# Projecting q and k ahead of the head loop of the non-causal attention layers

## The edit

In the two non-causal layers q and k of all 16 heads are projected in the prelude, two heads to one matmul (128 rows of weights), rounded and subtracted into staging buffers, stored to `qk_dram`, and loaded for each head by six transfers of 64 rows by 4 KB. A head then has 68 pieces (64 for maxima, 4 rows), placed in steps 2 to 31. All of head 0's pieces follow the prelude. The causal layer has a function of its own with the same work as before.

```diff
+        qk_dram = scratch("qk_dram", (2, 2, H * D, T))
...
-            pieces = [("q", 0, 0)] + [("k", c, 0) for c in range(NCH)] + [("q", c, 0) for c in range(1, NCH)]
+            pieces = []
+            for c in range(NCH):
+                pieces += [("max", qb, kc) for qb in range(QB * c, QB * (c + 1)) for kc in range(NCH)]
+                if c >= 1:
+                    pieces.append(("row", c - 1, 0))
+            pieces.append(("row", NCH - 1, 0))
...
+            START = 2
+            at_step = [[p for p in range(NP) if START + p * (ST - START) // NP == i] for i in range(ST)]
+            stage = [(q_a[:, 1], k_a[:, 1]), (fold[:, 0, 0], fold[:, 0, 1]), (fold[:, 1, 0], fold[:, 1, 1]),
+                     tuple(prob[:, 0:2, :].bitcast(F16).rearrange("p b (w t) -> p (b w) t", t=T)[:, k] for k in range(2))]
...
+                    # SyncE
+                    def store_qk(j):
+                        for w in range(2):
+                            g = 2 * j + w
+                            sp.wait_ge(sem["qk_lo"], past["qk_lo"] + NCH * (g + 1))
+                            for part in range(2):
+                                sp.dma_start(qk_dram[w, part, j * P:(j + 1) * P, :], stage[g % 4][part]).then_inc(qk_stored[g % 4], 16)
+                    def load_qk(n):
+                        s = n % 2
+                        rows = slice(n * D, (n + 1) * D)
+                        sp.dma_start(k_a[0:D, s, :], qk_dram[1, 0, rows, :]).then_inc(a_loaded[s], 16)
+                        sp.dma_start(k_a[D:P, s, :], qk_dram[1, 0, rows, :]).then_inc(a_loaded[s], 16)
+                        sp.dma_start(q_a[0:D, s, :], qk_dram[0, 0, rows, :]).then_inc(a_loaded[s], 16)
+                        sp.dma_start(q_a[D:P, s, :], qk_dram[0, 1, rows, :]).then_inc(a_loaded[s], 16)
+                        sp.dma_start(q_b[0:D, s, :], qk_dram[0, 0, rows, :]).then_inc(b_loaded[s], 16)
+                        sp.dma_start(k_b[0:D, s, :], qk_dram[1, 1, rows, :]).then_inc(b_loaded[s], 16)
...
                     for n in range(H):
+                        if 1 <= n < H - 1:
+                            sp.wait_ge(sem["scores_ready"], past["scores_ready"] + n * ST)
+                            load_qk(n + 1)
...
+                    # TensorE
+                    def projections(j):
+                        for w, b in ((0, FQ), (1, FK)):
+                            for c in range(NCH):
+                                u = (2 * j + w) * NCH + c
+                                if u >= 2:
+                                    pe.wait_ge(sem["qk_lo"], past["qk_lo"] + u - 1)
+                                pe.matmul(work[u % 2], w_t[:, b + j, :], xn_t[:, c * QC:(c + 1) * QC],
+                                          start=True, stop=True).then_inc(sem["qk_ready"], 1)
...
+                    # TensorE, before head 0 (ScalarE and VectorE in the same manner)
+                        gates_pe(pe, 0)
+                        gates_pe(pe, 1)
+                        projections(0)
+                        projections(1)
+                        gates_pe(pe, 2)
+                        mix_pe(pe, 0)
+                        mix_pe(pe, 1)
+                        projections(2)
+                        gates_pe(pe, 3)
+                        mix_pe(pe, 2)
+                        mix_pe(pe, 3)
+                        projections(3)
+                        mix_pe(pe, 4)
+                        mix_pe(pe, 5)
+                        projections(4)
+                        projections(5)
+                        mix_pe(pe, 6)
+                        mix_pe(pe, 7)
+                        projections(6)
+                        projections(7)
+                        pe.wait_ge(sem["qk_lo"], past["qk_lo"] + NU)
+                        for p in range(NP):
+                            piece(0, 0, p)
...
+                    # ScalarE, before head 0's copies
+                        for s in range(1, 4):
+                            act.wait_ge(sem[f"qk_stored{s}"], past[f"qk_stored{s}"] + 32 * 4)
```

More of the change, by code:

```diff
@@ L52 @@
 AHEAD = 3
-DIRECT_FROM = 4
 def build(nc, a, out):
@@ L497, in mix_dve, with moves @@
                                       v_st[:, u % 2, g:g + 8, 0, :], ALU.subtract).then_inc(sem["vals_split"], 1)
-            def moves(sp):
+            def moves(sp, store_qk, load_qk):
                 stores = {"pv": [0, 0], "mix": [0, 0]}
@@ L542, in moves @@
                     store_experts(u)
+                store_qk(0)
                 store_mix(0)
@@ L545, in moves @@
                 load(1)
+                for s in range(2):
+                    sp.wait_ge(sem[f"qk_stored{s}"], past[f"qk_stored{s}"] + 32)
+                load_qk(0)
+                store_qk(1)
+                store_mix(1)
                 store_experts(4)
                 store_experts(5)
-                store_mix(1)
                 load(2)
@@ L552, in moves @@
                 store_values(1)
+                store_qk(2)
+                store_mix(2)
                 store_experts(6)
                 store_experts(7)
-                store_mix(2)
                 load(4)
@@ L559, in moves @@
                 store_values(3)
+                store_qk(3)
                 store_mix(3)
@@ L577, in attention, with causal_attention @@
+        def causal_attention(bq, bk, bv):
             steps = []
             for c in range(NCH):
-                for kt in range(0, QB * (c + 1) if causal else NT, 2):
-                    steps.append((c, [(k, max(0, k - QB * c) if causal else 0) for k in (kt, kt + 1)]))
+                for kt in range(0, QB * (c + 1), 2):
+                    steps.append((c, [(k, max(0, k - QB * c)) for k in (kt, kt + 1)]))
             ST = len(steps)
@@ L584, in attention @@
             pieces = [("q", 0, 0)] + [("k", c, 0) for c in range(NCH)] + [("q", c, 0) for c in range(1, NCH)]
-            if not switch:
-                pieces += [("v", 0, 0), ("v", 1, 0)]
+            pieces += [("v", 0, 0), ("v", 1, 0)]
             NG = NT // 2
-            span = [2 * P * (gr + 1) if causal else T for gr in range(NG)]
+            span = [2 * P * (gr + 1) for gr in range(NG)]
             for c in range(NCH):
@@ L598, in attention @@
             NCAST = len(casts)
-            by_act = [p for p, q in enumerate(pieces) if q[0] == "row" or (q[0] == "max" and q[2] < DIRECT_FROM)]
-            by_dve = [p for p, q in enumerate(pieces) if q[0] in "qkv" or (q[0] == "max" and q[2] >= DIRECT_FROM)]
+            by_act = [p for p, q in enumerate(pieces) if q[0] in ("row", "max")]
+            by_dve = [p for p, q in enumerate(pieces) if q[0] in "qkv"]
             NA, ND = len(by_act), len(by_dve)
@@ L606, in attention @@
             max_end_of = {gr: p for p, gr in max_ends.items()}
[L608 to L614, removed]
             folds = []
-            for w in copied:
+            for w in span:
                 f = [w]
@@ L619, in attention @@
                     f.append(f[-1] // 2)
-                folds.append(f if w else [])
-            fold_before = [sum(max(len(f) - 1, 0) for f in folds[:gr]) for gr in range(NG + 1)]
+                folds.append(f)
+            fold_before = [sum(len(f) - 1 for f in folds[:gr]) for gr in range(NG + 1)]
             NF = fold_before[NG]
-            if switch:
-                gates_pe, gates_act, gates_dve, experts_lo, mix_pe, mix_act, mix_dve, moves = switch_prelude()
-            part = [range(NP * k // GATE_PARTS, NP * (k + 1) // GATE_PARTS) for k in range(GATE_PARTS)]
             SPREAD = ST - 3
@@ L631, in attention @@
             at_step[ST - 1].append(NP - 1)
-            WC = 2 if switch else 3
+            WC = 3
             PV_CREDIT, OC_CREDIT, OD_CREDIT = PB, 1, 2
-            first_head, heads = 0, H
             def width(q):
@@ L661, in attention @@
             with nc.Block() as block:
[L663 to L700, removed]
@@ L709, in _ @@
                     pool.wait_ge(sem["consts_set"], past["consts_set"] + 2)
[L710 to L720, removed]
+                    pool.memset(vpack[:, :, :, 2 * D:2 * D + 1], V_SCALE).then_inc(sem["consts_set"], 1)
                 @block.tensor
@@ L748, in piece @@
                             w = width(pieces[p])
-                            diag = causal and kc == i // QB
+                            diag = kc == i // QB
                             mm = pe.matmul(bank[:, 0:w], q_a[:, slot, i * P:(i + 1) * P], k_a[:, slot, kc * QC:kc * QC + w],
@@ L771, in scores @@
                         q = slice(c * QC + b * P, (c + 1) * QC)
-                        diag = causal and kt >= QB * c
+                        diag = kt >= QB * c
                         pe.matmul(dst, k_a[:, slot, kt * P:(kt + 1) * P], q_a[:, slot, q], start=True, stop=False)
@@ L783, in values @@
                         if kk == 0 and i == 0:
[L784 to L787, removed]
+                            pe.wait_ge(sem["v_packed"], past["v_packed"] + n + 1)
```

(167 more changed lines are left out.)

414 lines of the change are left out of this document (374 added, 40 removed).

## The computation

```python
q = einsum('btc,hdc->bhtd', x, Wq)
k = einsum('btc,hdc->bhtd', x, Wk)
gate_v = einsum('btc,hec->bthe', x, Ws)          # top 2 of 8 experts, sigmoid
v = einsum('bthe,bted->bhtd', mix_v, einsum('btc,edc->bted', x, Wv))
probs = softmax(einsum('bhid,bhjd->bhij', q * 64**-0.5, k), axis=-1)
attn = einsum('bhij,bhjd->bihd', probs, v)
# a top-2 mask of the experts and Wo follow
```

## Where the time went without the edit

| what | value |
|---|---|
| time, median of 3 runs | 4562.87 us (4562.35 to 4563.44) |
| the profiled execution | 4566.42 us, span 4564.7 us |
| TensorE matmul busy | 4017.1 us (88%) |
| VectorE busy | 3625.6 us (79%) |
| ScalarE busy | 3383.2 us (74%) |
| mean granted clock of TensorE | 0.944 |
| transfers | 125.90 MB, mean 28 GB/s |

### Its profile

How to read it: one execution, slowest core, us unless ns; L and a number is a source line. 1 busy time by engine, 2 the same in 40 slices (tenths; PEclk the granted TensorE clock), 3 DMA queues, 4 the chain that set the end, 5 groups by cost and what they waited for, 6 DMA issues and landing times. The chain is left out here.

```text
span 4564.7 us, 98619 instructions
## 1 busy us (share of the span) xinstructions
PE 4017.1 (88%) x34827; PEld 2587.9 (57%) x34827; DVE 3625.6 (79%) x5130; ACT 3383.2 (74%) x5614; POOL 69.3 (2%) x47
## 2 busy tenths in 40 slices
PE   4479999999999979999999984599999999999787
PEld 2256666666666656555555662365665665666655
DVE  6768898888888848777777847598888888988655
ACT  4368888888989748777777844498988988988322
POOL 0000000000000000000000000000000000000011
PEclk8689999999999989999999997699999999999888
DMA  3622111111111100000000004511211111111200
GB/s 87 141 62 26 20 21 22 18 21 22 18 21 22 21 19 1 2 2 2 2 2 2 1 33 112 110 20 20 23 20 18 22 20 18 23 19 21 58 1 10
DMA packets 460418, 125.90 MB, mean 28 GB/s; under 512 B 414064, under 2 KB 450032, under 8 KB 459904
## 3 DMA queue, kind: packets, MB, share of 16 engines
q1 hardware_dynamic: 459904, 118.95, 15.1%
HBM read 64.39 MB, written 54.53 MB: 26 GB/s over the span
## 5 line engine op out<-in xcount | busy, mean ns | idle before, releaser
L1043 DVE TENSOR_TENSOR prob<-prob 128x1024 f16<-128x1024 f32 (+2 forms) x1472 | 1724.3, 1215 | 123.2 <-ACT prob L895 94.8
L879 ACT ACTIVATE fold<-psum 128x512 f16<-128x512 f32 (+1 forms) x2688 | 1502.3, 599 | 64.1 <-PE psum L750 19.0
L797 PE MATMUL psum<-vpack,prob 128*128 128x129 f16 x10368 | 1443.0, 221 | 36.9 <-DVE prob L1043 18.0
L799 PE MATMUL psum<-vpack,prob 128*128 128x129 f16 x10368 | 1437.8, 220 | 0.0
L895 ACT ACTIVATE prob<-psum 128x1024 f32<-128x1024 f32 x1216 | 1245.7, 1028 | 50.3 <-PE psum L774 48.4
L797 PEld LDWEIGHTS psum<-vpack,prob 128*128 128x128 bf16 x10368 | 1011.7, 98 | 291.8 <-DVE prob L1043 63.8
L799 PEld LDWEIGHTS psum<-vpack,prob 128*128 128x128 f16 x10368 | 1017.0, 98 | 263.7 <-issue 44.0
L750 PE MATMUL psum<-qkv 128*128 128x512 f16 (+1 forms) x2688 | 1013.9, 379 | 54.7 <-ACT fold L879 23.4
L773 PE MATMUL psum<-qkv 128*128 128x512 f16 (+3 forms) x2688 | 1006.3, 374 | 54.1 <-issue 36.7
L774 PE MATMUL psum<-qkv 65*128 65x512 f16 (+3 forms) x2688 | 1010.6, 376 | 0.0
L1011 DVE TENSOR_TENSOR fold<-fold 128x2048 f16<-128x2048 f16 (+3 forms) x1040 | 764.4, 735 | 73.9 <-ACT fold L879 50.9
(11 more groups left out here) (188 smaller groups left out, 2744.8 us busy)
## 6 DMA issues: line engine op xcount, KB each, us to landing
pv_dram<-arena SPq DMA_DIRECT2D x32, 512.0 KB, 4.1
v_dram<-arena SPq DMA_DIRECT2D x16, 1024.0 KB, 6.6
vpack<-v_dram SPq DMA_DIRECT2D x32, 512.0 KB, 6.9
o_dram<-o_now SPq DMA_DIRECT2D x128, 128.0 KB, 1.9
arena<-o_dram SPq DMA_DIRECT2D x128, 128.0 KB
mix_dram<-shared SPq DMA_DIRECT2D x8, 256.0 KB, 2.3
shared<-mix_dram SPq DMA_DIRECT2D x128, 16.0 KB, 2.8
qkv<-in_L_ffn_TW SPq DMA_DIRECT2D x8, 256.0 KB, 3.8
```

The source lines that it names most:

```text
L797: pe.matmul(o_ps[:, b, 0:2 * D + 1], p_hi(i)[:, cols], v, start=kt == 0 and b % 2 == 0, stop=False, skip_group_check=True)
L799: mm = pe.matmul(o_ps[:, b, 0:2 * D + 1], p_lo(i)[:, cols], v, start=False, stop=end, skip_group_check=True)
L879: act.activation(fold[:, gr % 2, i % 2, kc * QC:kc * QC + w], bank[:, 0:w], ACT.Copy, scale=1.0 / MAX_UNIT).then_inc(sem["work_copied"], 1)
L1043: ins = dve.tensor_tensor(p_lo(i)[:, lo:up], prob[:, i % PB, lo:up], p_hi(i)[:, lo:up], ALU.subtract)
```

## On the chip

The kernel now needs 0.73% more time.

The changed kernel takes 4595.80 us (median of 4 runs, 4592.52 to 4599.64) against 4562.61 us of the kernel before on the same chip: a ratio of 1.0073, 95% interval 1.006 to 1.0085. It is 33 us slower, where 120 us faster was forecast. The profiled execution took 4594.54 us (span 4592.5 us).

What follows compares the result with a forecast made beforehand. TensorE was taken to bound the head loop, near 77 us a head. From 4563 us, 270 saved in the loops and 150 added by longer preludes gave 4443 us, with 8 chances in 10 between 4350 and 4540 us.

Steps and rivals of the forecast that it cites:

- 9 us saved in 15 heads of two layers, 270 us: Head loop, non-causal layers: removing projections, copies and subtractions takes a head from about 86 to 77 us, TensorE still the limit.
- The loads ... should mostly be hidden: Head loop: 1.5 MB a head, issued about 10 us before first use, mostly hidden with transfer engines 0.17 busy.
- The 68 pieces left are spread evenly over 30 steps: Head loop: a head's remaining pieces are levelled over 30 steps, with TensorE staying the limit near 77 us a head.
- Two layers: 150 us: Longer preludes of the two non-causal layers: 62 us for projections plus 13 us for head 0's copies in each.
- The chain of projections: Prelude: 64 projections instead of 8, two buffers deep, 1.1 us each; 56 more cost 62 us.
- Head 0's pieces behind the prelude: Prelude: head 0's 64 copies come after all projections and no longer fill gaps, a guessed 13 us more.
- The slow case: Head held at 83 us, loop gives back only 90 us, prelude costs 85 us a layer: 4643 us; slower 0.15.

## Afterwards

### Why the prediction was wrong

**The main cause of the measured outcome.** Projecting all heads in front adds 53 us to each of the two preludes (+107 us), and the head loops gave back only 41 us each (-82 us) where the removed work is worth 125 in one and 115 in the other. The other 84 and 74 us were lost at the end of a head, to two waits: a stall at the loop's jump back while 2 MB of loads are on their way, and a wait for the last row of maxima. With the loads of q and k taken out of the loop and the last maxima copied in step 28 of a head's 32 instead of step 30, and nothing else, the first layer's loop took 1197.8 us instead of 1281.9, the other's 1206.7 instead of 1280.9, and the kernel 4432 instead of 4596 us.

**"9 us saved in 15 heads of two layers, 270 us": the mechanism was right, the step to the time failed.** The forecast was that TensorE stays the limit at 77 us a head. With the wait for the row of maxima gone and the stall at the jump down from 7.4 to some 3 us a head took 77 us, 8.4 less than before in the first layer and 7.7 in the other. As written the change made it 84 us, where it had been 87 by the same count. The sum took work off the busiest engine, and did not go through the end of a head, where the change also moved a dependence and put a burst of transfers.

**"The loads ... should mostly be hidden": failed, and it was the largest miss.** The forecast looked at when the data were needed and at a transfer share of 0.17, a mean. The data did arrive nearly in time: TensorE waited for q and k 3.8 us in one layer's loop and 8.1 in the other's. But the loads and the values, 2 MB, run just when all engines jump to the top of the loop. There TensorE stood 7.4 us on average instead of 2.5. At the jump at 1046 us it stood 7.7 us, with the transfer engines 0.85 busy, and ScalarE stood 8.2 us ahead of an operation that uses no loaded data. Without the loads the stall was 3.0 us and the kernel took 4531 us; with the loads and no jump it was gone and the kernel took 4486 us; with half of the bytes moved behind the jump it was 5.5 us and the time 4567 us. What waits is the fetch of the instructions after the jump. With the loads, the first 16 KB instruction packet started 4.6 us into the 7.7 us stall at 1046 us, when the transfer engines had been filled by data; without them such a packet started 0.3 us into a stall of 3.1 us. Over the 12 jumps the packet came 50 us later, and the stalls were 53 us longer. That this packet is the one which TensorE stood for is read from its timing: the next matmul followed 1.6 to 1.9 us after its end at every one of these jumps.

The Trainium skill, page "Runtime: NRT & Kernel Launch", section "Instruction fetch mechanics", states that the sequencer fetches blocks of instructions ahead through a DMA queue of its own, and that "Branching breaks sequential prefetch": a taken branch to a target outside the pages held must first wait for a transfer. The traces agree: a stall of 2.5 us on average at the jump in the kernel before, 7.4 us with 2 MB on their way, none with the loop written out.

**"The 68 pieces left are spread evenly over 30 steps": told as a gain, it held a new wait.** Before, the last maxima were copied in step 27 and the row that needs them stood in step 31. Spread to the end, the last copies fall in step 30 and the row in step 31, and VectorE has them folded and reduced 4.1 us after the last copy ends. TensorE stood 2.6 us in each of 15 heads, 39 us a layer. Moving the last maxima back to step 28 ended the wait and made the kernel 51 us faster (4545 us); of the 78 us, 27 returned as waits for the loads (12 us in the two loops before, 39 after). Without the loads the same move was worth 99 us (4531 to 4432 us).

**"Two layers: 150 us" for the longer prelude: too high, and no cause of the miss.** It was 107 us. The chain of projections was priced at 1.1 us each and measured 0.8 to 1.0 (with 8 instead of 64 projections in the kernel without loads, the two preludes were 47 and 55 us shorter, 102 us for 2 x 56 of them, and the time fell from 4531 to 4422 us). Head 0's pieces behind the prelude, priced at 13 us a layer, cost 1 to 7.

**The slow case** (a head held at 83 us by "ScalarE and VectorE, both near 0.9, or late loads", prelude 85 us) had nearly the right length of a head for reasons that the runs rule out: neither engine became the limit, and the data were not late to speak of. It got 4643 us with a prelude priced 32 us a layer too high.

The two waits do not stand alone. From the changed kernel to the one without loads and with the last maxima in step 28, TensorE's waits in the two loops fell by 156 us, of 158 us by which the loops became shorter: the stalls from 88 to 37 us, the row waits from 78 to 0, those for late q and k from 12 to 0, and the small ones for ScalarE and VectorE from 27 to 12. Beside that its matmul-busy time, whose ends the profile models, fell from 2357 to 2344 us, and the granted clock of the loops rose from 0.96 to 0.99: after a 7.7 us stall a scores matmul takes 0.61 us instead of 0.38. What is not settled is the share of the clock. With the last maxima moved alone the busy time rose by 16 us, and with the loop written out it fell by 19 us; no run holds the clock apart.

### What to carry to other kernels

Work taken off the busiest engine is gained only if nothing new waits at the seams: read the last step of an iteration, in order, on every engine, before multiplying a saving by the number of iterations. A jump back of a loop is itself a user of the transfer engines, as the instruction packets at each of the 12 jumps show; a load burst placed "early enough" for its data can still be in the way there, and the mean transfer share says nothing on it. When a tail of slack (here 4 steps between the last maxima and the last row, of which 1 was left) is used up to level the load, the dependence that it covered comes back as a wait, and slack on one wait can hide another, so that two fixes together gave 164 us where one by one they gave 51 and 65.

### What the runs showed of the hardware

TensorE's wait at the jump in the kernel before (340 to 1500 us), then in the changed kernel (360 to 1540 us):

```profile
PE psum L773 <- issue: 15.0, 6, 2.8
```

```profile
PE psum L758 <- issue: 46.6, 6, 9.0
```

The jump of a loop cost 2.5 us on average in the kernel before (15.0 and 15.4 us in 6 stalls each of two layers), on TensorE and ScalarE at once, and 7.4 us (46.6 and 41.8) with 1.5 MB of loads issued in the 5 us ahead of it and 0.5 MB as it began. Instruction packets of 16 KB took 1.3 to 1.4 us each at the three jumps of the changed kernel between 1000 and 1400 us, once they moved; what differed was when they began.

The granted clock of TensorE went with it. After the stall it stood at 0.64 in the window 1050 to 1060 us, and was 1.00 again in the next. In the prelude it stayed low for longer, in the windows of the changed kernel:

```profile
260.00:270.00 10.00, 5.11 (x10) 1.04 (x10) 1.51 (x2) 5.50 (x11) 0.00 (x0) 0.50 1.12 236
270.00:280.00 10.00, 8.40 (x16) 1.56 (x15) 5.88 (x9) 8.53 (x16) 0.00 (x0) 0.50 0.34 76
280.00:290.00 10.00, 8.94 (x19) 1.75 (x18) 5.07 (x10) 8.74 (x17) 0.00 (x0) 0.50 0.00 0
290.00:300.00 10.00, 9.39 (x19) 1.85 (x19) 6.21 (x9) 9.19 (x16) 0.00 (x0) 0.50 0.00 1
```

At 0.50, the 1.2 GHz level, head 0's maxima matmuls take 0.61 us each, and TensorE reads as 84 to 94% busy in three of these windows. It is not full. Two matmuls and two ScalarE copies (0.60 us each) pass two buffers back and forth every 1.30 us, and each engine waits for the other once in every round:

```profile
273.18 1.10 PE L737 MATMUL psum<-qkv 128*128 128x512 f16 x2 [0.20 <-ACT fold L859]
273.82 1.09 ACT L859 ACTIVATE fold<-psum 128x512 f16<-128x512 f32 x2 [0.21 <-PE psum L737]
```

The same matmul takes 0.38 us in the head loop at a clock of 1.00, so the busy share at half the clock overstates the work. It has to be read together with the granted clock.
